# The part between alignment and experts computed on folded weights, and other load and issue orders in the distance stage

### Which function is being tuned?

```python
x = x + align(ctx_1024, layernorm(x))     # per batch, dynamic time warping
x = x + ffn(layernorm(x))

def align(small, large):                  # ctx 361 rows, x 100 rows
    D = sqrt(max(|a|^2 + |b|^2 - 2 a b, 0))
    R = dtw_cost(D)                       # R[i,j] = D[i,j] + min(up, left, diagonal)
    i_idx, j_idx = backtrack(R)
    return zeros.at[j_idx].add(small[i_idx])

def ffn(x):
    h = x + layer_norm(x, ln1_g, ln1_b) @ attn_w.T
    t = layer_norm(h, ln2_g, ln2_b)
    logits = t @ gate_w.T                 # 8 experts, the best 2, softmax over the two
    return h + sum over the chosen experts of w_e * (silu(t Wg_e) * (t Wu_e)) Wd_e
```

### What does the change do?

It touches two stages and puts work into a third.

- First stage: all of `x` is loaded ahead of the second pair's contexts, contexts come pair by pair (four loads where there were three), 17 idle products where there were 12 and two more behind the first transposes, and other orders on TensorE, ScalarE and VectorE.
- Cost recurrence: weights are folded between the groups of choice products. `attn_w` gets the gain of the first norm in `ffn` and is centred (minus its mean over the inputs); `gate_w` gets the second gain and is centred; a third block of 8 columns is the gate seen through the attention weights. Together they are `folded`, 256 + 16 columns per half. Biases become rows (`shift_row`, `gate_row`).
- Middle part: `xs` itself, the sum of `x` and the expansion, is transposed and multiplied with `folded`, so that one product gives the attention's output and both parts of the logits. Means are taken out by the centred weights, and deviations are applied behind the product by VectorE. The second norm's deviation comes from the first's variance. The second transposition and the product with `gate_w` are gone. Transpositions and products of early pairs stand between the expansions of later ones. GpSimd adds `shift_row`.

```diff
@@ -44,7 +44,7 @@
 BIG = 1e30
 EPS = 1e-5
 RING = 5
-IDLE = 12
+IDLE = 17
 SOON = 12
 TOP = 2
 ST = 128
@@ -52,6 +52,7 @@
 MT = -(-NB * J // ST)
 GW = 2 * HC * F
 DW = FC * H
+FW = H + 2 * NE
 
 
 def align_and_route(nc, x, ctx_t, ctx_n, ln, attn_t, gate_t, gate_proj, up_proj, down_proj, out):
...
@@ -186,6 +192,7 @@
             return main, tail
 
         LOADS = [(0, 2), (2, 2), (4, 4)]
+        PAIRS = [(2 * g, 2) for g in range(PG)]
 
         def parts(flat, n):
             by_k = flat.rearrange("p (k n) -> p k n", k=HC)
@@ -193,14 +200,8 @@
             tail = by_k[:, :, (NC - 1) * n * CR:n * NI].rearrange("p k (b r) -> p k b r", b=n)
             return by_k, main, tail
 
-        ctx_in = [parts(shared[:, HC * b * NI:HC * (b + n) * NI], n) for b, n in LOADS]
-
-        def ctx_of(g):
-            by_k, main, tail = ctx_in[min(g, 2)]
-            b = 2 * g - LOADS[min(g, 2)][0]
-            return main[:, :, :, b:b + 2, :], tail[:, :, b:b + 2, :]
-
-        ctx_at = [ctx_of(g) for g in range(PG)]
+        ctx_in = [parts(shared[:, HC * b * NI:HC * (b + n) * NI], n) for b, n in PAIRS]
+        ctx_at = [ctx_in[g][1:] for g in range(PG)]
         wflat = weights[:, :]
         gate_up_w = wflat[:, 0:2 * GW].rearrange("p (s k c f) -> p s k c f", s=2, k=2, c=HC)
         down_w = wflat[:, 2 * GW:2 * GW + RING * DW]
...
@@ -227,7 +227,13 @@
 
         spare = ctxn[:, :, :, :].rearrange("p c b h -> p (c b h)")
         zs = spare[:, 0:NB * H].rearrange("p (b h) -> p b h", b=NB)
-        hs = spare[:, NB * H:2 * NB * H].rearrange("p (b h) -> p b h", b=NB)
+        flat = xT[:, :, :, :].rearrange("p c b j -> p (c b j)")
+        gained = flat[:, 0:HC * H].rearrange("p (c o) -> p c o", c=HC)
+        by_output = flat[:, 512:512 + HC * H].rearrange("p (c h) -> p c h", c=HC)
+        bias_wide = flat[:, 1024:1024 + 2 * HC * J].rearrange("p (n c j) -> p n c j", n=2, c=HC)
+        gained_gate = flat[:, 1424:1424 + HC * NE].rearrange("p (c e) -> p c e", c=HC)
+        through = flat[:, 1440:1440 + HC * NE].rearrange("p (c e) -> p c e", c=HC)
+        gained_through = flat[:, 1456:1456 + HC * NE].rearrange("p (c e) -> p c e", c=HC)
 
         n = TOP * NB
         match = half[:, 0:n * ST].rearrange("p (n s) -> p n s", n=n)
...
@@ -350,9 +359,9 @@
         def _(sp):
             load_x(sp, 0)
             load_ctx(sp, 0)
-            load_ctx(sp, 1)
             load_x(sp, 2)
-            load_ctx(sp, 2)
+            for g in range(1, PG):
+                load_ctx(sp, g)
...
-            pool.wait_ge(s_norm, 2)
+            pool.wait_ge(s_norm, 4)
...
+            pool.memset(eps[:, 1:2], EPS * EPS).then_inc(s_pool, 1)
+            pool.memset(minus_mean[:, :], -1.0 / H).then_inc(s_pool, 1)
...
-            for g in range(PG):
+            def add_shift(g):
+                pool.wait_ge(s_y, g + 1)
+                pool.wait_ge(s_fold, 4)
+                pool.tensor_tensor(xn[0:J, 2 * g:2 * g + 2, :], xn[0:J, 2 * g:2 * g + 2, :],
+                                   shift_row[0:J, :].unsqueeze(1).to_broadcast([J, 2, H]), ALU.add).then_inc(s_yc, 1)
+
+            def add_h(g):
                 pool.wait_ge(s_h, g + 1)
                 pool.tensor_tensor(xs[0:J, 2 * g:2 * g + 2, :], xs[0:J, 2 * g:2 * g + 2, :],
-                                   hs[0:J, 2 * g:2 * g + 2, :], ALU.add).then_inc(s_sum, 1)
+                                   xn[0:J, 2 * g:2 * g + 2, :], ALU.add).then_inc(s_sum, 1)
+
+            add_shift(0)
+            add_shift(1)
+            add_shift(2)
+            add_h(0)
+            add_shift(3)
+            add_h(1)
+            add_h(2)
+            add_h(3)
...
@@ -514,23 +540,18 @@
         @block.scalar
         def _(act):
             act.wait_ge(s_pool, 2)
-            nc.scalar.activation(std[:, 1, 0:1], eps[:, :], ACT.Sqrt)
+            nc.scalar.activation(std[:, 1, 0:1], eps[:, 0:1], ACT.Sqrt)
+            act.wait_ge(s_pool, POOL_FIRST)
             load_x(act, 1)
 
             def first_deviation(g):
                 act.wait_ge(s_var, g + 1)
                 nc.scalar.activation(std[0:J, 0, 2 * g:2 * g + 2], mv[0:J, 0, 2 * g:2 * g + 2, 1], ACT.Sqrt,
-                                     bias=eps[0:J, :]).then_inc(s_std, 1)
+                                     bias=eps[0:J, 0:1]).then_inc(s_std, 1)
 
             def squares(g):
-                act.wait_ge(s_ct[min(g, 2)], 16 * (HC + 1))
-                if g < 2:
-                    nc.scalar.activation(ctx_sq[:, g, :, :], ctx_in[g][0][:, :, :], ACT.Square).then_inc(s_sq, 1)
-                else:
-                    nc.scalar.activation(ctx_sq_at[g][0].rearrange("p k c b r -> p k c (b r)"),
-                                         ctx_at[g][0].rearrange("p k c b r -> p k c (b r)"), ACT.Square)
-                    nc.scalar.activation(ctx_sq_at[g][1].rearrange("p k b r -> p k (b r)"),
-                                         ctx_at[g][1].rearrange("p k b r -> p k (b r)"), ACT.Square).then_inc(s_sq, 1)
+                act.wait_ge(s_ct[g], 16 * (HC + 1))
+                nc.scalar.activation(ctx_sq[:, g, :, :], ctx_in[g][0][:, :, :], ACT.Square).then_inc(s_sq, 1)
 
             def copy_turned_x(g):
                 act.wait_ge(s_tr, g + 1)
...
@@ -553,15 +574,15 @@
             first_deviation(1)
             squares(0)
             copy_turned_x(1)
-            squares(1)
             first_deviation(2)
             first_deviation(3)
+            squares(1)
+            copy_turned_x(2)
             distances(0, 2)
-            copy_turned_x(2)
             squares(2)
             copy_turned_x(3)
+            distances(2, 2)
             squares(3)
-            distances(2, 2)
             distances(4, 2)
             distances(6, 1)
             distances(7, 1)
...
+            def prepare_gains():
+                act.wait_ge(s_small, 48)
+                for c in range(HC):
+                    nc.scalar.activation(gained[:, c, :], attn_w[:, c, :], ACT.Identity, scale=ln_w[:, 0, c:c + 1])
+                    nc.scalar.activation(gained_gate[:, c, :], gate_w[:, c, :], ACT.Identity, scale=ln_w[:, 2, c:c + 1])
+                    for n in range(2):
+                        last = nc.scalar.activation(bias_wide[:, n, c, :], unit[:, 0:J], ACT.Identity,
+                                                    scale=ln_w[:, 2 * n + 1, c:c + 1])
+                last.then_inc(s_fold, 1)
+
+            def copy_centred():
+                act.wait_ge(s_folded, 1)
+                nc.scalar.activation(folded[:, :, 0:H], bank[4][:, :].rearrange("p (c o) -> p c o", c=HC), ACT.Copy)
+                nc.scalar.activation(folded[:, :, H:H + NE], bank[5][:, 0:HC * NE].rearrange("p (c e) -> p c e", c=HC), ACT.Copy)
+                nc.scalar.activation(by_output[:, :, :], bank[2][:, :].rearrange("p (c h) -> p c h", c=HC), ACT.Copy)
+                nc.scalar.activation(shift_row[0:J, :], bank[6][0:J, 0:H], ACT.Copy)
+                nc.scalar.activation(gate_row[0:J, 1, :], bank[5][0:J, 16:16 + NE], ACT.Copy).then_inc(s_fold, 1)
+
+            def copy_through():
+                act.wait_ge(s_folded, 2)
+                at = bank[5][:, 32:32 + HC * NE].rearrange("p (c e) -> p c e", c=HC)
+                nc.scalar.activation(through[:, :, :], at, ACT.Copy)
+                for c in range(HC):
+                    last = nc.scalar.activation(gained_through[:, c, :], at[:, c, :], ACT.Identity, scale=ln_w[:, 0, c:c + 1])
+                last.then_inc(s_fold, 1)
+
+            def copy_gates():
+                act.wait_ge(s_folded, 3)
+                nc.scalar.activation(folded[:, :, H + NE:FW], bank[5][:, 48:48 + HC * NE].rearrange("p (c e) -> p c e", c=HC),
+                                     ACT.Copy)
+                nc.scalar.activation(gate_row[0:J, 0, :], bank[5][0:J, 24:24 + NE], ACT.Copy).then_inc(s_fold, 1)
+
             act.wait_ge(s_pool, POOL_ALL)
             for g in range(W // GC):
+                if g == 8:
+                    prepare_gains()
+                if g == 11:
+                    copy_centred()
+                if g == 13:
+                    copy_through()
+                if g == 15:
+                    copy_gates()
                 s = g * GC
                 act.wait_ge(s_differ, g + 1)
                 differ = bank[g % 2][:, 0:2 * GC * BR].rearrange("p (n s r) -> p n s r", n=2, s=GC)
...
-            def deviation(n, g):
-                act.wait_ge(s_mv[n], g + 1)
-                nc.scalar.activation(std[0:J, n, 2 * g:2 * g + 2], mv[0:J, n, 2 * g:2 * g + 2, 1],
-                                     ACT.Sqrt, bias=eps[0:J, :]).then_inc(s_dev[n], 1)
-
-            def norm(n, g, src, ready):
-                act.wait_ge(s_scale[n], g + 1)
+            def deviation(g):
+                act.wait_ge(s_mv, g + 1)
+                nc.scalar.activation(std[0:J, 0, 2 * g:2 * g + 2], mv[0:J, 0, 2 * g:2 * g + 2, 1],
+                                     ACT.Sqrt, bias=eps[0:J, 0:1])
```

(352 more changed lines are left out.)

59 lines of the change are left out of this document (5 added, 54 removed).

### Where does the old version spend its time?

One profiled execution on the slowest core, in us unless ns is written; L12 is line 12 of the kernel. 1 busy time (PEld: TensorE's weight loads), 2 busy tenths in 40 slices (PEclk: granted clock), 3 DMA queues, 4 the chain that ended last, 5 costly groups with the idle time before them and its releaser, 6 DMA issues.

```text
span 364.2 us, 6452 instructions
## 1 busy us (share of the span) xinstructions
PE 276.7 (76%) x1866; PEld 245.7 (67%) x1867; DVE 171.0 (47%) x848; ACT 100.5 (28%) x379; POOL 55.5 (15%) x74
## 2 busy tenths in 40 slices
PE   5977376640006797762799999999999999999991
PEld 2756365530005575551599999999999999999980
DVE  3565588899999686627721211221211222212220
ACT  3356032226878514850021011011011011011100
POOL 3600000000000001210312112222112222111111
PEclk9789589995555999965799999999999999999997
DMA  7713789950000000014196878978886666786211
GB/s 204 212 34 86 108 219 335 419 225 0 2 0 1 3 0 0 3 36 144 29 288 220 245 232 293 299 223 305 292 253 195 184 203 219 246 257 183 76 14 16
DMA packets 35215, 57.39 MB, mean 158 GB/s; under 512 B 9477, under 2 KB 16485, under 8 KB 33809
## 3 DMA queue, kind: packets, MB, share of 16 engines
q10 hardware_dynamic: 19818, 32.33, 26.3%
q1 hardware_dynamic: 12304, 20.62, 17.5%
q0 software_dynamic: 3072, 4.20, 7.3%
HBM read 52.23 MB, written 4.91 MB: 157 GB/s over the span
## 4 chain that ended last, share of the span: by engine, by line
issue 36%; DVE 26%; PE 17%; POOL 7%; DMA 7%; ACT 5%; DVEq 0%; POOLq 0%; ACTq 0%; SPq 0%
POOL out L496 5%; DVE cost L826 5%; DVE reach L884 5%; DMA out<-big,target 4%; PE bank L1333 3%; PE bank L1233 3%; PE bank L1154 3%; DVE cost L821 2%; DVE below L866 2%; DVE reach L863 2%; PE bank L1194 2%; DVE shared L822 2%; POOL cost L478 2%; ACT xT L631 1%; ACT ctxn L623 1%
## 5 line engine op out<-in xcount | busy, mean ns | idle before, releaser
L1333 PE MATMUL bank<-big,weights 128*128 128x128 f32 x1024 | 119.7, 275 | 1.0 <-DVE big L1068 1.0
L1333 PEld LDWEIGHTS bank<-big,weights 128*128 128x128 f32 x1024 | 118.0, 192 | 2.2 <-DVE big L1068 1.2
L1077 DVE TENSOR_TENSOR big<-cost,bank 128x512 f32<-128x512 f32 x32 | 22.0, 687 | 111.1 <-PE bank L1333 75.0
L1345 PE MATMUL bank<-weights,big 128*128 x256 | 61.2, 382 | 0.3 <-issue 0.2
L669 ACT ACTIVATE cost<-bank 128x512 f32<-128x512 f32 x32 | 19.1, 597 | 147.4 <-PE bank L1333 147.4
L1345 PEld LDWEIGHTS bank<-weights,big 128*128 128x128 f32 x256 | 46.1, 190 | 5.9 <-issue 0.9
L1194 PE MATMUL bank<-attn_w,ident 128*128 128x256 f32 x58 | 16.7, 451 | 33.7 <-DVE reach L884 33.7
L1194 PEld LDWEIGHTS bank<-attn_w,ident 128*128 128x128 f32 x58 | 13.2, 233 | 36.2 <-issue 33.9
L478 POOL DMA_INDIRECT cost<-normed_rows,fetch x16 | 16.4, 1022 | 121.7 <-PE bank L1320 103.4
L496 POOL DMA_INDIRECT out<-big,target x16 | 25.3, 1584 | 36.6 <-DVE big L1084 32.9
L471 POOL TENSOR_TENSOR xs<-xs,ctxn 100x512 f32<-100x512 f32 x4 | 5.1, 1272 | 138.9 <-DVE ctxn L957 138.9
(11 more groups left out here) (220 smaller groups left out, 351.8 us busy)
## 6 DMA issues: line engine op xcount, KB each, us to landing
weights<-gate_proj ACTq DMA_DIRECT2D x30, 512.0 KB, 5.8
weights<-up_proj ACTq DMA_DIRECT2D x30, 512.0 KB, 7.1
weights<-down_proj SPq DMA_DIRECT2D x8, 1024.0 KB, 15.8
ctxn<-ctx_n SPq DMA_DIRECT2D x2, 1024.0 KB, 6.3
shared<-ctx_t SPq DMA_DIRECT2D x4, 300.0 KB, 5.7
shared<-ctx_t SPq DMA_DIRECT2D x2, 600.0 KB, 8.9
weights<-gate_proj SPq DMA_DIRECT2D x2, 512.0 KB, 12.0
weights<-up_proj SPq DMA_DIRECT2D x2, 512.0 KB, 12.7
```

What stands on the lines that cost most here:

```text
L1077: nc.vector.tensor_tensor(hidT[:, q, :, :], act_g[:, q, :].rearrange("p (f j) -> p f j", f=4), bank[2 + q][:, :].rearrange("p (f j) -> p f ...
L1333: last = nc.tensor.matmul(bank[2 * k + q][:, f * ST:(f + 1) * ST], gate_up_w[:, p, k, c, o:o + 128], tT[:, p, c, :], start=(c == 0), stop= ...
L1345: last = nc.tensor.matmul(bank[6][:, 0:H], hidT[:, q, f, :], down_w[:, bass.ds(at + o, H)], start=(q == 0 and f == 0), stop=(q == 1 and f ...
```

### How long did it take before?

| | us |
|---|---|
| median of 3 runs (364.8 to 366.91) | 365.64 |
| the profiled execution's own time | 365.95 |
| span of the profiled execution | 364.2 |
| PE busy | 276.7 (76%) |
| DVE busy | 171.0 (47%) |
| ACT busy | 100.5 (28%) |
| POOL busy | 55.5 (15%) |

### What did the forecast say?

The prediction took a chain of stages as the bound, with VectorE limiting the middle part and the time following from how early routing can start. Its sum was 365.6 - 10.5 - 3 + 1 = 353 us, range 349 to 358.5.

### Did it help?

Run time went down by 3.3%.

The kernel after takes 354.22 us as the median of 4 runs (352.41 to 355.97), beside 366.27 us for the kernel before, run alongside (4 runs, 364.8 to 367.49). The ratio is 0.9672, with a 95% interval of 0.961 to 0.9735: 12 us, or 3.3%, faster. The profiled execution took 352.41 us, with a span of 350.6 us, and so lies at the fast end. Runs more than 1.5% above the fastest of their kernel count as slow and stay out of medians; there was one, in the second experiment.

What follows compares the result with a forecast made beforehand.

Steps and rivals of the forecast that it cites:

- VectorE becomes the limit of the middle part: Middle part: VectorE's 6.2 us per pair sets the end; TensorE's last product ends near 147 us.
- the old chain: Middle part before: from the last expansion's end at 136.0 us to the first maximum at 164.72, 28.7 us.
- The gain was put at 10.5 us: Middle part: gives 11 us, taken as 10.5 for gaps.
- the schedule worked out pair by pair: Middle part: first product ends near 136 us, VectorE's 19 us behind it end near 155.5, before near 166.6.
- the 0.6 us deducted for gaps: Middle part: of a gain of 11 us, 10.5 was taken, to allow for gaps.
- the first stage gives 3 us: First stage: earlier `x` and more idle products save 3 us, though contexts still land last at the same time.
- the wait for the transposed `x` goes: First stage: earlier `x` takes away TensorE's 2.47 us wait for the third pair's transposed `x`.
- more idle products raise the clock: First stage: more idle products take away part of the low clock; no separate size given.
- The low clock that the prediction leaned on: First stage before: TensorE full from 9 to 21 us at a granted clock of 0.78.
- folding makes the last choices 1 us late: Cost recurrence: about 8 us of added TensorE work in its second half may delay the last choices by 1 us.
- The routing was taken as unchanged: Routing and tile loop: loop untouched from 181.9 us on; time follows from how early routing can start.

Runs made afterwards that it cites:

- the second experiment: Kernel after with all four expansions on TensorE ahead of the first transposition, folded products unchanged: 357.6 us (3 runs), ratio 0.9741 to the kernel before.

### Why was the prediction right, and which terms were off?

**The main cause.** The kernel is 12 us faster (366.27 to 354.22 us) because the middle part, from the first expansion to the experts' indices, went from 41.23 to 28.86 us. With the old first stage put back and only folding and middle part changed, that part was again 28.86 us and the kernel took 354.44 us, practically the same. Of the 12.4 us, 4.1 came back when all expansions were put ahead of the first transposition; the remaining 8.3 us are there with that order too. They belong to the folded middle part as a whole: one transposition and one product per pair instead of two, a transposed input that need not wait for its norm, other orders on ScalarE and VectorE, and no idle products. How they divide among these was not separated, but for the idle products: taken out of the kernel before, they made its middle part 0.9 us shorter. The other half of the test, old products without folding between the expansions, was not run, so how much the order alone would bring is not shown.

A part of the 12.4 us is clock. In the kernel before, TensorE stood at half clock in the last pairs' products:

```profile
153.68 3.23 PE L1264 MATMUL bank<-attn_w,xT 128*100 128x256 f32 x8 [0.25 <-ACT xT L631]
161.18 0.93 PE L1245 MATMUL bank<-ident,ctxn 100*128 100x100 f32 x4 [0.89 <-ACT ctxn L623]
163.18 1.50 PE L1273 MATMUL bank<-gate_w,xT 128*100 128x8 f32 x8 [1.08 <-ACT xT L631]
```

At full clock the same groups took 1.97, 0.56 and 0.79 us in that trace. That makes an estimated 2.3 us on the last pair's chain. The second trace of the old middle part has such stretches too (3.50 us for a group of 1.97); in all six traces of the new one TensorE kept the full clock until it was done. Why was not tested.

**The step that VectorE becomes the limit of the middle part.** The prediction replaced the old chain, 28.7 us from the end of the expansions to the first maximum, by VectorE's work pair behind pair. This held. It put the end of the first product 10.6 us behind the first expansion, that of the last product 21.6 us and VectorE's end 30.1 us behind it; measured were 10.1, 20.7 and 28.86 us, so TensorE ended 8.2 us before VectorE. Per pair, hidden state and logits were estimated at 3.9 us and measured at 3.90. With two more statistics per pair on VectorE the part grew by 1.95 us: the first, third and fourth pair's repeats show in full, 0.65 us each, and the second's was paid for by a delay of 0.66 us behind GpSimd that went away. The gain was put at 10.5 us and is 12.4: the part ended 1.3 us earlier than the schedule worked out pair by pair, and the 0.6 us deducted for gaps was not needed. What the schedule did not have is GpSimd: in each of the six traces of the new middle part a step of 0.16 us on VectorE lasted 0.26 to 0.92 us there.

**The step that the first stage gives 3 us,** because the wait for the transposed `x` goes and more idle products raise the clock. The size was fair and one reason wrong. The profiled pair of executions shows 5.0 us, but this stage differs between executions of the same code: the last distance sum started at 34.32, 33.21 and 31.74 us in three traces with the old stage (mean 33.1) and at 29.25, 29.28, 31.39 and 30.56 us in four with the new one (mean 30.1). The difference of the means is 3.0 us, and the two groups do not overlap, though only by 0.35 us. The wait did go: TensorE stood 2.47, 2.93 and 3.01 us for the third pair's transposed `x` in the three old traces, and had no such wait in the new ones. The low clock that the prediction leaned on, 0.78 from 9 to 21 us, belonged to that one execution: with the old stage put back, and its 12 idle products, the granted clock was 1.00 from 8.2 to 18.2 us, and so it was with the new orders and 12 idle products, where the last sum started at 30.75 us. The idle products bought nothing that can be seen; the earlier x and the new orders are left as the cause, and were not parted. A later stretch of half clock did go with the wait: all three old traces have one around it (24.5 to 27.9, 20.3 to 27.1 and 20.9 to 24.3 us), and with the new orders none falls before 27.1 us.

At the end of the kernel little of the 3 us can be seen: with the old first stage it took 354.44 us, 10.8 less than the kernel before in the same series, and with the new one 354.22 us, 12.0 less. In the two profiled executions, 3.9 us of an earlier first cost step became 1.8 us at the end; 1.3 us of the difference went where the next step looks.

**The step that folding makes the last choices 1 us late.** The mechanism was right, and the size right only at full clock. TensorE had 8.8 us of folding work (8 were estimated) from 56.1 us on. What the folding costs is the time from the last cost step to the way back, and it follows the clock that TensorE is granted while it computes the last choices:

| kernel | half clock among the last choices | last cost step to way back, us |
|---|---|---|
| before | none | 4.35 |
| before, without its eight idle products | from 75.5 us on, 0.6 us behind the last cost step | 5.13 |
| after, folding behind the last choices | none | 4.35 |
| after, old first stage | none | 4.99 |
| after | 66.3 to 69.7 us | 6.27 |
| after, statistics twice | 68.1 to 71.5 us | 6.28 |
| after, all expansions first | 66.6 to 76.9 us | 9.55 |
| after, 12 idle products | 68.4 to 78.6 us | 9.56 |

Folding at full clock cost 0.6 us, 3.4 us of half clock made it 1.9, and 10.3 us of it 5.2. With the folding moved behind the last choices the interval was 4.35 us again, and that kernel took 351.21 us in its one run. What the prediction left out is that the clock can fall while TensorE has a backlog to work off. The windows of the kernel after (us, busy time of each engine, then the clock):

```profile
60.00:64.00 4.00, 3.75 (x29) 3.34 (x29) 3.53 (x25) 1.16 (x5) 0.00 (x0) 1.00 1.02 422
64.00:66.70 2.70, 1.86 (x14) 1.86 (x15) 2.39 (x17) 1.23 (x5) 0.00 (x0) 0.93 1.04 431
66.70:69.00 2.30, 2.30 (x12) 2.30 (x11) 2.07 (x17) 0.94 (x5) 0.00 (x0) 0.50 0.98 410
```

of the same work with the old first stage, some 4 us later, at full clock:

```profile
66.80:70.20 3.40, 2.31 (x20) 2.10 (x19) 3.01 (x22) 2.28 (x9) 0.00 (x0) 1.00 1.01 422
70.20:73.60 3.40, 3.31 (x31) 3.10 (x29) 3.07 (x23) 1.49 (x7) 0.00 (x0) 1.00 1.01 422
```

and of the kernel before:

```profile
61.10:66.70 5.60, 3.33 (x24) 2.75 (x23) 4.93 (x36) 1.67 (x6) 0.00 (x0) 1.00 1.07 403
66.70:71.00 4.30, 2.79 (x20) 2.27 (x19) 3.80 (x27) 1.11 (x4) 0.00 (x0) 1.00 1.02 419
```

In the kernel after TensorE stood still from 63.75 to 64.84 us, was busy without a gap from there on, and was granted 1.2 GHz from 66.3 us. With the old first stage it stood still as long, from 67.59 to 68.69 us, and kept 2.4 GHz. So the kernel's work alone does not decide it, and whether the earlier first stage brings the fall is open, as one trace is too few. Without a backlog a low clock costs little here: 0.8 us in the kernel before, where the clock fell behind the last cost step.

**The routing was taken as unchanged.** Chosen experts to first tile product took 14.69 us before and 16.09 after. 0.5 us of it is a load of the sigmoid's table, which ScalarE used to do while VectorE waited for logits (first line, before) and now does in VectorE's way (1.28 us, ending behind the choice of experts):

```profile
163.15 1.28 ACT L663 ACT_TABLE_LOAD   x1
...
151.67 1.28 ACT L730 ACT_TABLE_LOAD   x1
152.97 0.22 ACT L730 ACTIVATE tops<-tops 100x16 f32<-100x16 f32 x1
...
153.21 0.17 DVE L1093 CAST w_part<-tops 100x16 bf16<-100x16 f32 x1 [0.92 <-ACT tops L730]
```

Most of the other 0.9 us is clock again. The same ten idle products ahead of the tile loop took 3.82 us in the profiled run of the kernel before and 4.62 us in that of the kernel after, where more of them ran at half clock:

```profile
175.25 3.82 PE L1194 MATMUL bank<-attn_w,ident 128*128 128x256 f32 x10
...
160.54 4.62 PE L1296 MATMUL bank<-attn_w,ident 128*128 128x256 f32 x10
```

It can't be put down to the change: in the second trace of the old routing, that of the kernel before without its eight idle products, they took 4.62 us too, and the routing 15.82 us.

**The sum.** Predicted: -10.5 - 3 + 1 = -12.5 from 365.6. In the profiled pair: -12.4 - 5.0 + 1.9 + 1.4 + 0.3 = -13.8, less by 0.2 at the end. The medians give -12.0; that other executions lose more to the folding fits this, but was not shown run by run. Gains and costs were both put too small, and the errors cancelled: that the total came within 1.2 us, 353 forecast and 354.22 measured, is in part luck.

### What carries over to other kernels?

Where a chain of norm, transposition and product repeats per tile, fold the norms' gains and means into the weights, so that the product no longer waits for the norm; then count what is left on the engine that applies the deviations, as it becomes the limit, and look what another engine does beside its small steps. Put the preparation where its engine has nothing due: TensorE's idle time inside a stage that is fed step by step had room for the 8.8 us at full clock, at a cost of 0.6 us, and none at half clock, at a cost of up to 5.2 us. Before a term is built on a low clock or an arrival time in the first microseconds, look whether a second trace has it.

### What was not expected of the hardware?

TensorE's granted clock fell to half while the engine was busy, 1.5 us behind a pause of 1.1 us, and stayed there though it was busy without a gap: from 66.3 to 69.7 us in the kernel after, and from 66.6 to 76.9 us with all expansions first, in kernels that are the same up to that point.

The Trainium skill (TensorE: Matmul & The Clock Gate, section "What's actually happening") ties the lower level to an engine that has been idle, and has activity release it. The rows above do not agree: the kernel that kept TensorE less busy here, 3.33 of 5.60 us, kept the full clock, and the busier one lost it.

A small step on VectorE, 100x2 elements, was stretched from 0.16 to as much as 0.92 us when it began during GpSimd's add of 100x512 elements, and ended within 0.03 us of the add's end in all six traces of the new middle part. Larger steps of VectorE ran beside the same adds at their usual length, 0.74 us for two statistics.
